# A vision tower on one core: the second main pass written out, copies shared, mixing pieces moved two steps forward

**Profile.** One profiled execution on the slowest core, in us unless ns is written; L12 is line 12 of the kernel. 1 busy time (PEld: TensorE's weight loads), 2 busy tenths in 40 slices (PEclk: granted clock), 3 DMA queues, 4 the chain that ended last, 5 costly groups with the idle time before them and its releaser, 6 DMA issues. The chain is left out here.

```text
span 771.0 us, 23143 instructions
## 1 busy us (share of the span) xinstructions
PE 712.3 (92%) x8977; PEld 477.6 (62%) x8977; DVE 460.3 (60%) x748; ACT 446.7 (58%) x857; POOL 264.8 (34%) x284
## 2 busy tenths in 40 slices
PE   5599999999987989999999889997999799899997
PEld 3466666666654569777776878885555233466664
DVE  3589999999997470257758700001788645255555
ACT  2367777777764457443432556664788667444442
POOL 2988888989850252000000000000000077222220
PEclk9899999999999999999999999998999899799999
DMA  3022213331100460022352300000000000011111
GB/s 91 15 82 78 85 42 102 102 100 49 41 17 1 82 135 21 1 58 58 73 89 87 87 12 0 0 0 1 0 1 0 1 0 0 1 42 42 42 42 54
DMA packets 55062, 33.44 MB, mean 43 GB/s; under 512 B 25066, under 2 KB 51288, under 8 KB 55000
## 3 DMA queue, kind: packets, MB, share of 16 engines
q1 hardware_dynamic: 52086, 31.72, 15.9%
q10 hardware_dynamic: 2914, 0.84, 0.5%
HBM read 20.49 MB, written 4.72 MB: 33 GB/s over the span
## 5 line engine op out<-in xcount | busy, mean ns | idle before, releaser
L1557 ACT ACTIVATE big<-bank,dvec 128x128 f32 x256 | 94.0, 368 | 94.7 <-PE bank L1493 86.2
L1499 PE MATMUL bank<-big,wt 128*128 128x128 f32 (+1 forms) x704 | 137.0, 277 | 0.8 <-ACT wt L1119 0.8
L966 POOL CAST halves<-big 128x512 fp32r<-128x512 f32 x16 | 9.8, 611 | 328.7 <-ACT big L955 328.6
L1499 PEld LDWEIGHTS bank<-big,wt 128*128 128x128 f32 x704 | 107.7, 194 | 1.0 <-issue 0.9
L1493 PE MATMUL bank<-big,wt 128*128 128x128 f32 (+1 forms) x504 | 106.7, 294 | 0.4
L1493 PEld LDWEIGHTS bank<-big,wt 128*128 128x128 f32 x504 | 78.9, 192 | 36.1 <-issue 30.8
L770 ACT ACTIVATE big<-bank 128x1024 f32<-128x1024 f32 x64 | 65.6, 1025 | 40.9 <-PE bank L601 40.9
L700 DVE TENSOR_REDUCE big<-bank 128x16 f32<-128x1024 f32 x64 | 77.9, 1218 | 8.9 <-PE bank L588 8.6
L588 PE MATMUL bank<-big 32*64 32x256 f32 x1024 | 71.2, 393 | 11.8 <-POOL big L817 7.4
L703 DVE TENSOR_TENSOR big<-bank,big 128x1024 f32<-128x1024 f32 x64 | 78.3, 1224 | 3.9
L1750 PEld LDWEIGHTS bank<-big 128*128 128x128 f32 x256 | 47.2, 194 | 32.0 <-ACT big L1777 13.7
(11 more groups left out here) (169 smaller groups left out, 1323.5 us busy)
## 6 DMA issues: line engine op xcount, KB each, us to landing
big<-spread_mix SPq DMA_DIRECT2D x16, 512.0 KB, 5.9
big<-big SPq DMA_DIRECT2D x56, 128.0 KB, 2.0
big<-in_x SPq DMA_DIRECT2D x32, 128.0 KB, 2.4
big<-spread_in SPq DMA_DIRECT2D x16, 256.0 KB, 5.8
out<-big SPq DMA_DIRECT2D x32, 128.0 KB, 1.7
experts<-in_L_ffn_Wr SPq DMA_DIRECT2D x4, 512.0 KB, 4.2
const<-in_consts ACTq DMA_DIRECT2D x1, 450.0 KB, 4.3
spread_in<-wt ACTq DMA_DIRECT2D x8, 32.0 KB, 4.2
```

Source lines behind the costliest of these rows:

```text
L1499: pe.matmul(self.bank[g][par], self.w_b[g], x, start=True, stop=False)
L1557: act.activation(self.state_at(k, g), self.bank[g][par], self.m.ACT.Tanh, bias=self.bias).then_inc(ready[g], 1)
```

**Starting point.**

- median of 3 runs: 773.76 us (773.45 to 776.1)
- the profiled execution's own time: 772.77 us
- its span: 771.0 us
- busy: PE, DVE, ACT, POOL: 712.3, 460.3, 446.7, 264.8 us
- mean granted TensorE clock: 0.975
- experts' copies on VectorE: 241.34 to 246.35 us
- first layer's main pass: about 306 to 419 us
- second layer's warm steps: about 424 to 452 us
- second layer's main pass: about 455 to 529 us

**Task.**

```python
h = window_attention(x)                       # 8x8 windows, 8 heads, RoPE, projection
x = layernorm(h) @ in_W.T + in_b              # 64 -> 128; a "scan" block of two layers:
for l in range(2):
    bx, dx = x @ B_W[l].T + B_b[l], x @ D_W[l].T + D_b[l]
    h0 = zeros; hs[t] = tanh(hs[t-1] @ A_W[l].T + bx[t])          # a recurrence over 512 steps
    x = layernorm(x + hs @ C_W[l].T + C_b[l] + dx, ln_w[l], ln_b[l])
h = h + x @ out_W.T + out_b
# routed feed-forward: each sequence uses one of 16 expert matrices per layer, plus a shared one
h = h + routed_ffn(layernorm(h), route_id, Wi, Wr, Ws, Wo)
```

**Change tried.** TensorE runs the second main pass as 64 written-out steps (`main_step`) instead of `main_pass`, whose loop has four steps; ScalarE's side stays a loop. The experts' groups rotate through five PSUM banks instead of three, and VectorE and ScalarE copy them in turn. Each mixing piece is issued two steps earlier; two pieces of the tail thereby fall into the pass. In slot 14 VectorE scales pairs 10 and 11, and from there each pair one slot earlier. The first normalisation's sends have a semaphore each, and ScalarE no longer waits for `scaled` in front of them.

```diff
@@ turn_experts (PE), and the copies
-                    if g < 3:
+                    if g < len(turn_banks):          # (0, 1, 2, 3, X1)
                         pe.wait_ge(S.shifted, GROUPS_T * TILES)
                     else:
-                        pe.wait_ge(S.added, g - 2)
+                        before = g - len(turn_banks)
+                        pe.wait_ge(S.added[before % 2], before // 2 + 1)
...
-                        for g, (l, e) in enumerate(fours):
+                        for g in range(0, len(fours), 2):
+                            l, e = fours[g]
                             dve.wait_ge(S.turned, g + 1)
                             dve.tensor_copy(m.experts[:, l, e:e + 4, 0:HID],
-                                            m.bank[g % 3].rearrange("p (n c) -> p n c", c=128)).then_inc(S.added, 1)
+                                            turn_bank(g).rearrange("p (n c) -> p n c", c=128)).then_inc(S.added[0], 1)
...
+                if kind == "drain":
+                    for g in range(1, len(fours), 2):
+                        l, e = fours[g]
+                        act.wait_ge(S.turned, g + 1)
+                        act.activation(m.experts[:, l, e:e + 4, 0:HID],
+                                       turn_bank(g).rearrange("p (n c) -> p n c", c=128), ACT.Copy).then_inc(S.added[1], 1)
@@ both_layers (PE)
-            R1.main_pass(pe, R1.summed, R1.stepped, WARM)
+            for k in range(COLS):
+                R1.main_step(pe, k)
@@ FirstNorm.send (ACT)
         act.wait_ge(self.rstd, g + 1)
-        at_least(act, self.scaled, 2 * (g - 4) + 1)
@@ FirstMix
+    def due(self, s):
+
+        last = self.PAIRS - 2
+        first = s - self.LAG + (s > last)
+        return range(max(first, 0), min(s - self.LAG + 1 + (s >= last), self.PAIRS))
...
     def between(self, pe, k):
 
-        s, part = (k - 5) // 4, (k - 5) % 4
+        s, part = (k - 3) // 4, (k - 3) % 4
...
     def close(self, pe, R):
 
         last = self.PAIRS - 1
-        self.statistics(pe, last - 2)
         for g in range(R.GROUPS):
             pe.wait_ge(R.stepped[g], WARM + R.MAIN)
-        self.product_d(pe, last)
...
-            k = s - self.LAG
-            if within(k, self.PAIRS):
+            for k in self.due(s):
```

More of the change, by code:

```diff
@@ L504, in attention_signals @@
     sem, S = m.sem, Names()
-    S.turned, S.added = sem("at_experts_turned"), sem("at_experts_added")
+    S.turned = sem("at_experts_turned")
+    S.added = [sem("at_experts_added_dve"), sem("at_experts_added_act")]
     S.x_turned, S.x_placed, S.qk_mm, S.copied = (sem("at_" + n) for n in ("x_turned", "x_placed", "qk_mm", "copied"))
@@ L532, in window_attention @@
     fours = [(l, e) for l in range(LAYERS) for e in range(0, EXPERTS, 4)]
+    turn_banks = (0, 1, 2, 3, X1)
+    turn_bank = lambda g: m.bank[turn_banks[g % len(turn_banks)]]
     def over_tiles(eng, tile):
@@ L633, in turn_experts @@
                     l, e = fours[g]
-                    if g < 3:
+                    if g < len(turn_banks):
                         pe.wait_ge(S.shifted, GROUPS_T * TILES)
                     else:
-                        pe.wait_ge(S.added, g - 2)
+                        before = g - len(turn_banks)
+                        pe.wait_ge(S.added[before % 2], before // 2 + 1)
                     pe.wait_ge(experts_in[l], 32)
                     for n in range(4):
-                        last = pe.transpose(m.bank[g % 3][:, 128 * n:128 * n + 128], m.experts[:, l, e + n, 0:HID], ident)
+                        last = pe.transpose(turn_bank(g)[:, 128 * n:128 * n + 128], m.experts[:, l, e + n, 0:HID], ident)
                     last.then_inc(S.turned, 1)
@@ L656, in tile @@
                     if kind == "drain" and gq == 0:
-                        turn_experts(range(3))
+                        turn_experts(range(len(turn_banks)))
                     if v_next and gq == 0:
@@ L676, in tile @@
                 if kind == "drain":
-                    turn_experts(range(3, len(fours)))
+                    turn_experts(range(len(turn_banks), len(fours)))
             qk_product(0, 0)
@@ L1081, in __init__ @@
         self.log, self.rstd, self.scaled = (sem("in_" + n) for n in ("log", "rstd", "scaled"))
-        self.sent = [sem(f"in_sent{n}") for n in range(4)]
+        self.sent = [sem(f"in_sent{g}") for g in range(self.GROUPS)]
         self.spread = [sem(f"in_spread{n}") for n in range(4)]
@@ L1125, in send @@
         act.wait_ge(self.rstd, g + 1)
-        at_least(act, self.scaled, 2 * (g - 4) + 1)
         act.dma_start(self.m.spread_in[g].rearrange("a c (r n) -> (c r) a n", n=32),
-                      self.inverse[:, 64 * g:64 * g + 64].rearrange("r (a n) -> r a n", a=2)).then_inc(self.sent[g % 4], 16)
+                      self.inverse[:, 64 * g:64 * g + 64].rearrange("r (a n) -> r a n", a=2)).then_inc(self.sent[g], 16)
     def scalar(self, act):
@@ L1145, in sync @@
             start = NT * COL_ORDER[2 * g]
-            sp.wait_ge(self.sent[g % 4], 16 * (g // 4 + 1))
+            sp.wait_ge(self.sent[g], 16)
             at_least(sp, self.scaled, 2 * (g - 3))
```

**Predicted.** The prediction took chains passing between engines, not one full engine, as the bound where the change acts. It summed 773.76 - 4.3 (second main pass) - 2.7 (mixing) - 0.2 (copies) = 766.6 us and forecast 766.5, between 763.0 and 769.8.

**Outcome.** New time over old: 0.9898, so faster.

The changed kernel takes 766.66 us (median of 4 runs, 763.84 to 768.02), the kernel before 773.61 us (median of 4 runs): 6.95 us less. The ratio of the runs is 0.9898 with a 95% interval of 0.9868 to 0.9928 (the two medians alone give 0.9910). Forecast were 766.5 us and 763.0 to 769.8.

The account below looks back on a forecast made before the run.

Parts of the forecast that it names:

- the largest term: Second main pass: written-out steps save 0.29 us in each of 15 rounds of four, 4.3 us.
- the second term: Mixing pieces at the seam of the two layers: issued earlier, with two pairs in one slot, they save 2.7 us.
- the loop's edge: Second main pass, TensorE: each round's excess over four written-out steps, 0.32 us, comes from the edge of its loop.
- The step that failed: Second layer's warm steps: earlier pieces and pairs 10 and 11 in one slot put pairs 11 to 13 ahead, up to 3.5 us.
- the chain of the last two pairs: Mixing's end: inversion, store and read back stay, move less than the rest and may hold up a warm step, about 1 us.
- the products moved out of the tail: End of the first main pass: products leaving the tail now stand in the pass, so that end moves little.
- The copies: Experts' copies: ScalarE helps from 243.4 with four copies of 0.69 us, ending near 246.2 instead of 246.35; 0.2 us.
- The sends: First normalisation: ScalarE's send did not wait where a wait is dropped, so nothing is gained.
- The strongest way to a slower time: Pair 11's copy is late, later pairs slip some 4 us each, written-out pass no faster: about 778 us; over 0.5% slower, 0.02.

**Why the prediction was right, and where it was not.**

The forecast was 766.5 us, faster, as the sum of 4.3 us from the second main pass, 2.7 us from the mixing and 0.2 us from the experts' copies. Measured were 766.66 us. The time and the largest term held; the second term was mis-sized, and that the total fits so closely is partly chance: in the two profiled executions the stages that the change touches give only 4.4 of the forecast 7.2 us, and another 1.77 us lie ahead of and behind them, where nothing was changed.

**The main cause is the written-out second main pass.** Forecast: the loop's round of four steps takes 4.52 us, four written-out steps 4.20, of which 0.29 us a round would be won, 4.3 us in 15 rounds. Measured: the pass went from 72.90 to 68.59 us, 4.31 us. With the kernel before changed in this alone the time fell from 774.8 to 770.5 us (ratio 0.9942, interval 0.9920 to 0.9965), and the changed kernel with the loop alone put back took 772.4 us. The 0.29 us is right on the average only: thirteen rounds won the full 0.32 us each, so nothing had to be taken back for ScalarE's own loop, and the first nine steps won 0.12 us in all, where TensorE's clock stood at half for a part in both traces. That the two come to the forecast sum is luck.

**What makes the loop slow was told too narrowly.** The forecast called the 0.32 us a round the loop's edge. With a loop of eight steps a round took 8.90 us; a pure edge would give 8.72, a pure cost per step 9.04. So about 0.14 us is the edge, where the trace has a branch of 208 ns on TensorE's queue, and 0.045 us falls on each step, where register instructions of 32 to 51 ns compute the wait's value and the addresses (that these are the cause is read from the trace and not shown by a run of its own). Unrolling the loop twice as far would have won less than half of the excess.

**The mixing was mis-sized: 2.7 us forecast, 0.9 us in the trace, nothing measurable alone.** A pair is 512 columns of the first layer's mixing. VectorE evicts it, later inverts its deviations, these are stored to DRAM and read back to all partitions, and then VectorE scales the pair; a slot is VectorE's turn in which it evicts one pair and scales an earlier one. The step that failed is that pieces two steps earlier, with pairs 10 and 11 scaled in one slot, would put pairs 11 to 13 ahead of their steps and win up to 3.5 us, with only about 1 us set against it for the chain of the last two pairs (inversion, store, read back).

The wait of 2.67 us for pair 11 did vanish. But 0.96 us that ScalarE loses at pair 12 was counted as a wait for VectorE as well; there TensorE runs 64 small products of its own, and after the change ScalarE loses 0.97 us. And the chain of the last pairs cost 2.1 us, since TensorE now waited 0.89 and 1.22 us for pairs 14 and 15. The scaling of pair 15 already set the end of the warm steps in the kernel before: it ended at 446.68, and TensorE's next product began at 446.73. So the warm steps could become shorter only by as much as that scaling came sooner, 0.91 us counted from their first tanh (20.90 before, 19.99 after), and they fell from 27.30 to 26.40 us.

Little of the lead reached it. Counted from the start of the first layer's pass, VectorE's evictions of pair 13 began 2.0 us sooner and not two full mixed steps (about 1.8 us each), because the pieces moved over the two short, unmixed steps at the start of the pass (1.05 us each). The second scaling in slot 14, 1.13 us, with a longer wait for that slot's second eviction (0.85 instead of 0.40 us), used up all but 0.4 us of it by the inversion behind. Most of the other 0.5 us came from pair 14's store, 2.38 instead of 2.82 us, and in four traces of the same code that store took from 1.46 to 2.42 us. With one pair scaled in each slot again the last inversion ended 1.1 us sooner against the start of the warm steps, and they took 25.70 us in its one trace; the whole, at 767.5 us, was not to be told from the change. So the early lead was real, and the double slot spent most of it.

**That the products moved out of the tail change little held.** The first main pass grew by 1.53 us, the stretch behind it shrank by 1.55 us.

**The copies: right at their place, lost behind it.** Forecast 0.2 us, measured 0.74 us up to the next stage's first product. The 0.2 us came mostly from pricing ScalarE's four copies at 0.69 us each, from its row of another activation; its three merged copies took 1.56 us, 0.52 each. In the next stage 1.56 us were lost, since TensorE stood at half clock longer, some 6.8 us with the copies changed alone against 3.4 us in a kernel with the old copies. Two of three traces with the old copies, on the other hand, had the half clock beside the copies themselves (6.5 and 6.6 us there, not 5.35). Alone the copies left the time where it was (ratio 0.9997, 0.9983 to 1.0012). The forecast had no term for the clock.

**The sends were right.** ScalarE's send of a group's inverse deviations did not wait where a wait was dropped, so nothing was forecast. With the mixing and the sends changed but the copies not, the stage took 35.15 us from its first product to the first tanh, beside 35.12 before; ScalarE's longest waits there are for VectorE's evictions, before and after.

**The strongest way to a slower time did not come.** It was that pair 11's copy would not have landed in its new slot. It had: both scalings ran back to back in 2.35 us.

**What is not explained.** In the two profiled executions 1.77 of the 6.0 us lie in stages that the change does not touch (0.54 ahead, 1.23 behind). The parts alone make 0.62% (0.31 to 0.93 by their intervals together), the whole 1.02% with an interval from 0.72 to 1.32; the difference appears where copies and mixing stand together, may be noise, and remains open.

**What to carry to other kernels.**

Where two engines hand short steps to each other, a hardware loop on the engine that feeds the chain can cost in two places, at its edge and in every step; read both from the step times inside a round, and compare them with written-out steps of the same kernel. When work is moved forward for a chain, follow the lead link by link to the last item: here an extra 1.13 us put into one slot of VectorE spent most of it before it reached the pair that sets the end. And a part that saves time at its own place may be worth nothing in the whole, so time it alone.

**What the runs showed of the hardware.**

- A wait of 2.6 us on TensorE can be dear beyond itself: at the same wait of the same code the granted clock stayed at 1.00 in two executions (warm steps 27.3 and 27.2 us) and in a third fell within the wait and stood at 0.56 over the next 7 us (29.9 us). The Trainium skill's page "TensorE: Matmul & The Clock Gate", section "What's actually happening", knows two states, half and full rate; rows of one microsecond from the traces before and after agree, they show 0.50 or 1.00 but for those in which it changes.
- The clock also fell where the profile shows TensorE busy without a gap: near the end of a run of 26 one-column products (2.00 us busy of 2.00, clock 0.50).
- VectorE was slow where GpSimd ran: four small operations on weights took 2.90 us in the changed kernel and 0.87 before, and their end, 280.97, lies at the end of GpSimd's two products (278.29 + 2.59). In the kernel before those products ran 1.5 us later, and there two other small operations of VectorE took 1.27 and 1.30 us that took 0.24 and 0.21 after. The Trainium skill's "GPSIMD Engine Reference", section "Specifications", states that the two share SBUF interfaces and contend when VectorE's operation is in a two-port performance mode or has two SBUF inputs; the rows fit, but none shows which of the two these operations are. Here it cost nothing, since ScalarE's table load (280.80 + 1.28) let the first tanh start only at 282.09.
- The small store to DRAM ahead of a pair's read back took 1.43 us to the issue of that read where the read before it had been issued 5.78 us earlier (419.24, then 425.02 to 426.45), 2.38 us in another such place (426.45, then 432.24 to 434.62), and 3.61 us where it had been issued 1.53 us earlier (434.62, then 436.15 to 439.76). That last store ended as the read ahead of it landed: in seven of the eight traces the next read was issued 0.16 to 0.36 us after VectorE, waiting for pair 14's copy, had begun to scale it (439.60, then 439.76 in the changed kernel). In four traces with the same code at this place the last store took 2.45, 3.61, 4.39 and 4.38 us, and the warm steps 25.3, 26.4, 27.3 and 27.6 us.
